# Expert weights split in eight pieces of 512 columns, spread over the steps of the expert before

**Trace summary.** One profiled execution on the slowest core, in us unless ns is written; L12 is line 12 of the kernel. 1 busy time (PEld: TensorE's weight loads), 2 busy tenths in 40 slices (PEclk: granted clock), 3 DMA queues, 4 the chain that ended last, 5 costly groups with the idle time before them and its releaser, 6 DMA issues.

```text
span 2087.1 us, 37565 instructions
## 1 busy us (share of the span) xinstructions
PE 1891.4 (91%) x12842; PEld 1671.0 (80%) x12842; DVE 1246.6 (60%) x2494; ACT 688.8 (33%) x1317; POOL 335.7 (16%) x541
## 2 busy tenths in 40 slices
PE   3878888887399989999999899899999999999998
PEld 3766666666288978998999799799989988999998
DVE  3998899898277575445444544544454454444444
ACT  2666666765322212222222222222222222222222
POOL 4343544443300031002000200200020011000000
PEclk9999999999599999999999999999999999999999
DMA  4656556563100111001000100000010000000000
GB/s 91 85 89 92 75 89 92 78 89 51 51 3 0 41 41 41 0 0 41 1 0 1 42 0 0 29 12 0 0 42 0 0 1 1 0 0 11 21 20 31
DMA packets 80590, 65.90 MB, mean 32 GB/s; under 512 B 38664, under 2 KB 75632, under 8 KB 78448
## 3 DMA queue, kind: packets, MB, share of 16 engines
q1 hardware_dynamic: 80496, 64.66, 16.9%
HBM read 30.98 MB, written 8.39 MB: 19 GB/s over the span
## 4 chain that ended last, share of the span: by engine, by line
PE 67%; DVE 3%; issue 1%; ACT 0%; DVEq 0%; ACTq 0%
PE psum L994 34%; PE psum L981 33%; DVE h_hi L883 1%; DVE h_lo L885 1%; ACT h_raw L817 0%; DVE stage L937 0%; PE psum L1021 0%; PE psum L1041 0%; DVE x L893 0%; DVE w_lo L857 0%; ACT w_hi L809 0%; DVE x L959 0%; PE psum L1031 0%; DVE bit L931 0%; DVE tried L933 0%
## 5 line engine op out<-in xcount | busy, mean ns | idle before, releaser
L817 ACT ACTIVATE h_raw<-psum,b 128x512 f32<-128x512 f32 x512 | 351.8, 687 | 1145.1 <-PE psum L981 1145.1
L883 DVE CAST h_hi<-h_raw 128x512 fp32r<-128x512 f32 x512 | 245.7, 480 | 694.7 <-ACT h_raw L817 690.8
L994 PE MATMUL psum<-w_hi,h_hi 128*128 128x256 f32 x2048 | 581.9, 284 | 38.6 <-DVE h_lo L885 36.4
L994 PE MATMUL psum<-w_hi,h_lo 128*128 128x256 f32 x2048 | 579.3, 283 | 0.0
L994 PE MATMUL psum<-w_lo,h_hi 128*128 128x256 f32 x2048 | 579.0, 283 | 0.0
L994 PEld LDWEIGHTS psum<-w_hi,h_hi 128*128 128x128 f32 x2048 | 389.0, 190 | 68.2 <-DVE h_lo L885 42.5
L981 PE MATMUL psum<-x2T_hi,w_hi 128*128 (+1 forms) x1024 | 411.8, 402 | 9.1 <-DVE w_lo L857 4.9
L994 PEld LDWEIGHTS psum<-w_lo,h_hi 128*128 128x128 f32 x2048 | 395.4, 193 | 18.7
L981 PE MATMUL psum<-x2T_lo,w_hi 128*128 (+1 forms) x1024 | 407.1, 398 | 0.0
L885 DVE TENSOR_TENSOR h_lo<-h_raw,h_hi 128x512 fp32r<-128x512 f32 x512 | 393.0, 768 | 17.7
L981 PE MATMUL psum<-x2T_hi,w_lo 128*128 (+1 forms) x1024 | 400.8, 391 | 0.0
(11 more groups left out here) (142 smaller groups left out, 1461.7 us busy)
## 6 DMA issues: line engine op xcount, KB each, us to landing
q_stk<-q_hi SPq DMA_DIRECT2D x64, 128.0 KB, 4.2
k_stk<-k_hi SPq DMA_DIRECT2D x64, 128.0 KB, 4.9
stage<-in_w1T SPq DMA_DIRECT2D x8, 1024.0 KB, 4.8
stage<-in_w2T SPq DMA_DIRECT2D x8, 1024.0 KB, 6.8
x<-in_x SPq DMA_DIRECT2D x16, 256.0 KB, 2.7
ctx_raw<-in_ctxT SPq DMA_DIRECT2D x16, 256.0 KB, 3.5
k_stk<-k_lo SPq DMA_DIRECT2D x32, 128.0 KB, 5.0
q_stk<-q_lo SPq DMA_DIRECT2D x32, 128.0 KB, 5.5
```

Source lines behind the costliest of these rows:

```text
L817: act.activation(h_raw[j % 2][:], h_bank[j % HB], ACT.Gelu_apprx_tanh, bias=b1_now[s][:, j:j + 1]).then_inc(gelu_done, 1)
L883: dve.tensor_copy(h_hi[j % HN][:], h_raw[j % 2][:]).then_inc(h_hi_done, 1)
L994: last = pe.matmul(y_bank[y][:, c, :], a[j % HN][:, tok], m[s][:, j, :], start=(j == 0 and i == 0 and c % 2 == 0), stop=(j == JC - 1 and i ...
```

**Old kernel.**

- time, median of 3: 2087.76 us (2086.0 to 2088.87)
- profiled execution, span: 2087.1 us
- TensorE matmul busy: 1891.4 us (91%)
- VectorE busy: 1246.6 us (60%)
- ScalarE busy: 688.8 us (33%)
- GpSimd busy: 335.7 us (16%)
- chain that ended last: PE 67%, of that L994 34% and L981 33%; DVE 3%

**Reference program.**

```python
x = x + xattn(ctx, layernorm(x))           # 16 batches, 16 heads
x = layernorm(x) into the expert layer:
logits = einsum('bld,ed->ble', x, gate_weight)
kth_val = sort(logits.reshape(-1))[expert_k - 1]
gates = logits * (logits >= kth_val)
h = gelu(einsum('bld,ehd->bleh', x, w1) + b1)      # E=8, H=1024, D=256
y = einsum('bleh,edh->blde', h, w2) + b2.T
out = einsum('blde,ble->bld', y, gates)
```

**Patch.** GpSimd's split of the next expert's weights is cut from four instructions over 2,048 columns into eight pairs (a cast, then a subtraction) over 512 columns. Each pair waits until a given number of steps of the running expert have been used: 2, 8, 14 and so on to 44 in experts 1 to 6, and 50 to 57, one a step, in expert 0. The pieces write the weight set that the running expert does not use. `w_ready` is raised after the last piece.

```diff
--- before.py
+++ after.py
@@ -724,8 +724,8 @@
     y_bank = [psum[:, 4 + 2 * s:6 + 2 * s, :].rearrange("p a (c d) -> p (a c) d", d=D) for s in range(2)]
 
     b_loaded, b2_stacked, out_stored = sem("bias_loaded"), sem("b2_stacked"), sem("out_stored")
-    w1_hi_done, w2_hi_done, w_ready, first_w1_hi, first_w2_hi, first_w1, first_w2 = (sem(n) for n in (
-        "w1_hi_done", "w2_hi_done", "w_ready", "first_w1_hi", "first_w2_hi", "first_w1", "first_w2"))
+    w_hi_done, w_ready, first_w1_hi, first_w2_hi, first_w1, first_w2 = (sem(n) for n in (
+        "w_hi_done", "w_ready", "first_w1_hi", "first_w2_hi", "first_w1", "first_w2"))
     h_full, gelu_done, h_hi_done, h_split, h_used, y_free = (sem(n) for n in ("h_full", "gelu_done", "h_hi_done", "h_split", "h_used", "y_free"))
     gT_full, gT_ready, b2_split, b2_full, b2_added = (sem(n) for n in ("gT_full", "gT_ready", "b2_split", "b2_full", "b2_added"))
     b1_set, ones_set, rows_set = sem("b1_set"), sem("ones_set"), sem("rows_set")
@@ -789,18 +789,26 @@
             pool.memset(b2_rows[:].bitcast(F32), 0.0).then_inc(rows_set, 1)
             pool.memset(gates_split[:].bitcast(F32), 0.0).then_inc(rows_set, 1)
 
-            def split(e, s):
-                pool.wait_ge(raw_loaded, 32 * e + 32)
-                pool.wait_ge(h_used, N_T * (e - 1) + FREE_USED)
-                alone(pool, pool_passed)
-                pool.tensor_copy(w1_hi[s][:], w1_raw).then_inc(w1_hi_done, 1)
-                pool.wait_ge(w1_hi_done, e)
-                pool.tensor_tensor(w1_lo[s][:], w1_raw, w1_hi[s][:].bitcast(F32), ALU.subtract)
-                pool.tensor_copy(w2_hi[s][:], w2_raw).then_inc(w2_hi_done, 1)
-                pool.wait_ge(w2_hi_done, e)
-                pool.tensor_tensor(w2_lo[s][:], w2_raw, w2_hi[s][:].bitcast(F32), ALU.subtract).then_inc(w_ready, 1)
-
-            over_experts(pool, lambda: None, split)
+            def split(e, s, start, apart):
+
+                chunk = KC * H // 4
+                pool.wait_ge(raw_loaded, 32 * e + 64)
+                for i in range(8):
+                    raw, hi, lo = ((w1_raw, w1_hi, w1_lo), (w2_raw, w2_hi, w2_lo))[i // 4]
+                    part = slice(chunk * (i % 4), chunk * (i % 4) + chunk)
+                    raw, hi, lo = (a.rearrange("p c n -> p (c n)")[:, part] for a in (raw, hi[1 - s][:], lo[1 - s][:]))
+                    pool.wait_ge(h_used, N_T * e + start + apart * i + FREE_USED)
+                    alone(pool, pool_passed)
+                    pool.tensor_copy(hi, raw).then_inc(w_hi_done, 1)
+                    pool.wait_ge(w_hi_done, 8 * e + i + 1)
+                    last = pool.tensor_tensor(lo, raw, hi.bitcast(F32), ALU.subtract)
+                last.then_inc(w_ready, 1)
+
+            def spread(e, s):
+                if not (isinstance(e, int) and e == E - 1):
+                    split(e, s, 2, 6)
+
+            over_experts(pool, lambda: split(0, 0, N_T - 14, 1), spread)
 
         @block.scalar
         def _(act):
```

**Forecast.** TensorE was taken to set the pace in the seven later experts, at 2.80 us a step. 2087.8 - 51 - 5 + 2 gave about 2034 us, between 2028 and 2048 us 8 times in 10.

**Outcome.** Change in run time: -2.6%.

The kernel took 2032.28 us (median of 4 runs, 2029.67 to 2033.26) against 2086.88 us before, run beside it. The ratio is 0.9735, 95% interval 0.9716 to 0.9754: 2.65% faster; the medians lie 54.6 us apart.

A forecast was written before the change was run, and what follows sets the result against it.

The forecast's parts named there:

- The mechanism: At each split: VectorE's SBUF work and GpSimd's exclude each other per instruction; TensorE waits for h_lo, twice per expert.
- The fit of a piece: Between h_lo's end and the next h_hi: a piece of 1.8 us ends near 964.9, h_hi slips some 0.1 us.
- The rival way to slower: Pieces miss the gap: each of 56 holds h_lo 1.2 us, clock drop adds 0.7 us; 2135 us; slower: chance 0.03.
- That the piece has to start at the beginning of VectorE's pause: Within a step: the piece should take the port at 963.17 at the latest, before VectorE's next cast at 964.81.
- The size of 8.5 us for each split in experts 1 to 6: Each expert takes 187.7 us against 179.2 for sixty-four steps; six splits give back 6 x 8.5 = 51 us.
- Expert 0's split: Expert 0, one piece a step where VectorE has more to do: gives back about 5 of its 8 us.
- The 2 us to be given back at steps 8 and 32: Pieces at steps 8 and 32 meet the gated adds and cost back 2 us.

**Why the prediction was right, and which terms were off.**

Forecast were 2034 us and a gain of about 54 us; measured were 2032.28 us and 54.6 us.

The main cause, shown: GpSimd splits the next expert's weights in SBUF while VectorE splits the hidden block into a rounded part h_hi and a rest h_lo, and a long GpSimd instruction keeps these two of VectorE waiting until it has ended. Cut to a quarter and held six steps apart, the pieces hold VectorE in experts 1 to 6 for less than TensorE can absorb. Before, a 4.6 us subtraction stretched an h_lo from 0.69 to 4.9 us, or an h_hi from 0.43 to as much as 4.8 us. TensorE waited for h_lo 11 times beside the splits of experts 1 to 6, 28.5 us in all, and was busy for 16.7 us longer in these experts (1093.3 against 1076.6 us after), as it ran at half clock behind some of the waits; together these are the 45 us by which the six experts got shorter. None of these waits is left, and an expert without other disturbance takes 179.20 us, which is 64 undisturbed steps of 2.80 us. With instructions of the old length, merely spread over the expert, the kernel took 2115.09 us (ratio to before 1.012); with instructions of half the length 2061.47 us (0.9869); with the short ones in a row 2043.03 us (0.9774); with the short ones held apart 2032.28 us (0.9735).

- **The mechanism**, that the two engines exclude each other and TensorE waits for h_lo, held. That h_lo is held twice in every expert was read from one split: it is so in experts 2, 4 and 6, while in experts 1, 3 and 5 the subtractions held h_hi (2.3 to 4.8 us instead of 0.43), and in expert 5 TensorE waited once only, 1.83 us.
- **The fit of a piece**, about 1.8 us from the end of h_lo and the next h_hi late by some 0.1 us, came out: at the first piece of expert 1, 1.84 us (769.34 to 771.18) and 0.14 us. The rival way to slower, that the pieces would not fit and each would cost 1.9 us, did not come about: from expert 1 on h_hi was held for 0.14 us at most, against a slack of 0.7 us, estimated from the run with pairs of 1,024 columns (h_hi 1.68 us late, 1.0 us lost).
- **That the piece has to start at the beginning of VectorE's pause** was part of the argument, and the runs don't bear it out. With each piece delayed to the end of that pause the kernel took 2035.04 us (ratio 0.9738 against 0.9735).
- **The size of 8.5 us for each split in experts 1 to 6** was too large. Between the bias copies that open them, experts 1 to 5 took 938.35 us before and 904.07 us after, 6.9 us less each; expert 6 gave 189.88 - 179.20 = 10.7 us. The six give 45 us, not 51. The step that failed: all time over 64 x 2.80 us was put down to the split, but experts 3 and 5 also hold a further pause, in both kernels (182.96 and 183.09 us beside the 179.20 of experts 2, 4 and 6 after). In experts 2 to 5, from which the size was read, the change gave 6.6 us each; the other 1.9 us are that pause, some 3.8 us in two of the four. In the program it lies where the loop over pairs of experts goes back to its start; whether that is the cause, no run here shows. Before, it lay right beside expert 3's split, so that the undisturbed stretch from 1170 to 1335 us began behind it. TensorE's waits from 1148 to 1170 us before:

```profile
PE psum L981 <- issue: 1.9, 1, 1.9
PE psum L994 <- issue: 1.3, 1, 1.3
```

- **Expert 0's split**, put at 5 of 8 us, gave more: from its bias copy to that of expert 1 the kernel took 194.39 us against 202.02, 7.6 us less. Its pieces did not come one a step as forecast: the load of w2 landed late, and the first six ran in a row from 724.50 to 738.27 us. They held h_hi and h_lo by up to 1.1 us, and TensorE waited for 0.3 us in all there, against 5.9 us before.
- **The 2 us to be given back at steps 8 and 32**, where a piece meets VectorE's four gated adds at the end of a tile, were not given back: the adds took 1.65 us as ever while GpSimd subtracted beside them. The step from which the prediction read its pause shows this already: between the h_lo that ends at 963.17 and the next h_hi at 964.81 the adds fill the pause, at their usual length, while GpSimd's 2.17 us cast runs from 962.75 (the line below). The adds read one operand from PSUM and one tensor from SBUF. The Trainium skill's page "SBUF — State Buffer", section "Who interferes with whom", says that a VectorE instruction with at most one SBUF input, outside the two-port modes, does not contend with GpSimd; the trace agrees. h_hi, a cast with one SBUF input, was held (2.11 us beside a 2.40 us subtraction), so by that rule it would have to be in a two-port mode, which no run here shows by itself.

```profile
963.09 1.65 DVE L893 SCALAR_TENSOR_TENSOR x<-psum,gates,x 128x256 f32<-128x256 f32 x4
```

- So the total was met because an overstated term and two understated ones nearly cancelled: 45 us instead of 51, 7.6 instead of 5, and nothing given back instead of 2, together 52.6 us where 54 were forecast. That part is luck. The two profiled executions lie 57.2 us apart, as 4.6 us more were there already when the expert layer began (its first matmul came at 565.4 us against 570.0); what part of the medians' 54.6 us lies ahead of the change in this way, the two profiles cannot tell.

**What to carry to other kernels.**

Where GpSimd works beside VectorE on SBUF as here, look at the length of its longest single instruction, not at its busy time: it went up by 25 us here while the kernel gained 54.6 us. Find how late VectorE may be before the engine that sets the pace waits (0.7 us here), and cut GpSimd's instructions until they hold it for less; pieces in a row then keep most of the gain (2043.03 us here), and holding them apart brings the rest (2032.28 us). Before a loss is put down to one cause, compare with a stretch that has all the other causes too.

**What the runs showed of the hardware that was not expected.**

- Two waits far apart cost more than two side by side. Spread over the expert, the two 4.6 us subtractions of expert 2 cost 11.3 us, side by side 7.9 us, where the second wait was 1.48 us instead of 3.4. Behind each wait of 3.4 us the granted clock fell (0.58 over 7 us in one such stretch), while the four waits of up to 0.8 us in an expert with pairs of 1,024 columns left it at 1.00.
- The same attention code ended at different times: the expert layer's first matmul came between 565.4 and 570.0 us in the six profiles, with no order by kernel. A difference of a few microseconds between two profiles may lie wholly ahead of a change.
